# A macaron block on one core: feed-forward tiles in pairs, bias rows in f32r, and own orders for the late steps

## The chip, the cores and the metric

The kernel runs on one core of a Trainium2 chip. The metric is the device time of one execution in microseconds (us), the median of several runs. All inputs start in the chip's main memory and the output ends there.

## The reference

The input is `x` of 4 batches x 512 tokens x 128 channels. The block is a macaron: half a feed-forward, an attention-like layer, half a feed-forward.

```python
x = x + 0.5 * ffn(layernorm(x))
x = x + attn(layernorm(x))
x = x + 0.5 * ffn(layernorm(x))
```

`ffn` is a mixture of 8 experts that is computed densely: each expert has a first layer 128 to 512 with gelu and a second layer 512 to 128, and the outputs are summed with weights that are zero for all but the two best experts of a token (`combine`). `attn` normalizes, projects to a branch `z`, a gated branch, keys `K` and values `V`; a causal convolution of four taps with silu gives `x_conv`, from which gates and queries are projected, with bias rows `in_proj_b` and `gate_b`. Keys and queries are divided by their norms. Then a recurrence runs over the 512 tokens of a batch, for 16 heads:

```python
Sd = rotate_and_decay(S, ct, st)                 # 2 x 16 state
pred = einsum('bhsd,bhd->bhs', Sd, kt)
S = Sd + bt * (vt - pred)[..., None] * kt[:, :, None, :]
```

The states are read with the queries, projected, normalized in groups over all 512 tokens of a batch (group norm), multiplied by silu of `z`, joined with `D_param * x_conv` and projected out.

## The kernel before

The 512 tokens of a batch are cut in 4 parts of 128, and a chunk is one part of all 4 batches: 512 columns. A software pipeline of seven steps, s = -2 to 4, runs the chunks through the layers. In step s these run side by side: the first feed-forward of chunk s+2 (`ffn`, steps -2 to 1), the projections, convolution, gates, keys and queries of chunk s+1 (`ahead`, steps -1 to 2), the recurrence of chunk s (`rec`, steps 0 to 3), and the output of chunk s-1 (`prev`, steps 1 to 4). Behind the steps follow the group norm and output projection of batch 0, and then four second feed-forwards, one for each batch (`ffn2`, a loop of three and a last one written out), in which the group norm and output projection of the next batch are woven in.

On TensorE (PE) a feed-forward has 32 tiles. An *up* is three f32r matmuls of 128x512 into one of four PSUM banks `h_ps` (high and low halves of input and weights, L882 to L884). ScalarE (ACT) takes it with gelu into one of four buffers `hb` (`hidden`, L561). A *down* is four fp32 matmuls of 128x128 into `y_ps` (L922); each shows as two records. After four downs VectorE (DVE) adds the expert's output with its weight to the sum (`combine`, L1275). The tile's down comes `LAG` = 3 slots after its up. A buffer of `hb` is free again when the down four tiles before is done (`hid_used`).

The order on each engine is written out by hand: `step(s)` on each of PE, ACT and DVE runs over slots `q` of 0 to 34, and each slot first lists the small jobs that have their place there and then an up and a down (PE) or a hidden tile (ACT); DVE lists its jobs between the combines. A job on PE that goes through the two banks `m_ps` takes them in turn in the order of the table `SLOT`. Semaphores carry the waits between the engines.

The names that matter below. The router: `route` (logits on PE), the exponent `pexp` (ACT, L544), the choice of two experts (DVE, up to `comb`, L1264), `weights_T` (L903, transposes of `comb` on PE) and `bias2`. In `keys` and `gates` a one-row matmul of an fp32 row of ones with the bias opens each sum (L975, L983). ACT's functions need tables: `table(...)` loads one (L534, ACT_TABLE_LOAD), and each of ACT's pieces of attention ends by loading the gelu table again. `att_norms` (L1304) sums squares of keys and queries, ACT makes them reciprocal roots (`n`, L678), `att_inverse` uses them. `att_band` (L1450 to L1460) makes the products of decays and dots, `att_solve` (L1469, L1471) solves blocks, `segment` (L1480 to L1483) is an eighth of the scan. `out_turn` makes `ret`, PE transposes it, `out_back` (L1524) copies the transpose `retT`, and `out_of` projects it (L1041, two jobs `o0` and `o1`, L734 on ACT). `gn_stats` (L1641 to L1654), with two tiny matmuls `gn_mean` (L1152) and `gn_var` (L1156), is the group norm's statistics.

Of the kernel before, what the change touches and what calls it, by code (L numbers as in the profile page):

```python
# [20 lines left out]
ALU = mybir.AluOpType  # L21
# [42 lines left out]
NROW = _lay(ROWS, [("b_kv", DI + 2 * H), ("gate_b", NG * H), ("log_dt", H), ("freq", H), ("rev", E)])  # L64
NCONST = 4
# [9 lines left out]
LAG = 3  # L75
# [32 lines left out]
def macaron(nc, x, cols_d, rows_d, const_d, wr_d, w1_d, w2_d, b2_d, win_d, gw_d, qw_d, ro_d, ow_d, out):  # L108
    with ExitStack() as ctx:
# [11 lines left out]
        rows = sb("rows", [P, NROW])  # L121
# [20 lines left out]
        def row(name):  # L142
            return rows[:, ROWS[name][0]:ROWS[name][1]]
# [45 lines left out]
        gk, xk, qs = (sb(n, [P, B, 2, H, HD]) for n in ("gk", "xk", "qs"))  # L189
        kTt = w1s[:].rearrange("p a (b t) -> p (a b) t", t=P)  # L190
# [39 lines left out]
        r2 = sb("r2", [P, NB, BLK])  # L230
# [20 lines left out]
        exp_ls_ready = sem("exp_ls_ready")  # L251
        dve_stat, dve_stat2, dve_ffn, dve_mid, dve_rec, dve_back, dve_gn = (sem(f"dve_{n}") for n in ("stat", "stat2", "ffn", "mid", "rec", "back", "gn"))
# [43 lines left out]
        def next_of(s):  # L296
            return -2 <= s < NT - 3

        SLOT = [
# [7 lines left out]
            (7, [("o1", "o")], lambda s: rec_of(s - 1)),  # L307
# [5 lines left out]
            (10, [("z0", "z"), ("z1", "z")], ahead_of),  # L313
# [11 lines left out]
            (27, [("theta", "theta")], ahead_of),  # L325
# [3 lines left out]
        PLAN = [(-3, "turnx", "turnx")] + [(s, nm, e) for s in STEPS for _, part, on in SLOT if on(s) for nm, e in part]  # L329
# [34 lines left out]
        def _(sp):  # L364
# [8 lines left out]
            for dst, src in ((const, const_d), (wr32, wr_d), (rows, rows_d.partition_broadcast(P)), (cols, cols_d), (b2, b2_d)):  # L373
                sp.dma_start(dst[:], src).then_inc(ld_par, 16)
            for e in range(2):
                sp.dma_start(w1s[:, e, :], w1_d[e]).then_inc(ld_w1[e], 16)
            sp.dma_start(w2[:], w2_d.rearrange("e (c p) d -> p e c d", p=P)).then_inc(ld_w2, 16)
# [44 lines left out]
        def _(pool):  # L422
# [31 lines left out]
            for i in range(CC * KS):  # L454
                nc.gpsimd.tensor_scalar(cw[:, i], ident, col("conv_w", i), None, ALU.mult).then_inc(cw_ready, 1)
            for hh in range(2):
# [73 lines left out]
        def _(act):  # L530
            act.sem_inc(gelu_done, HBANKS)

            def table(name):
                nc.scalar.preload_act_table_set(name)  # L534
# [145 lines left out]
            def magnitude(s):  # L680
# [7 lines left out]
                table(GELU)  # L688

            def decays(s):  # L690
# [11 lines left out]
                table(GELU)  # L702

            def drive(s):
# [5 lines left out]
                table(GELU)  # L710

            def turning(s):
# [6 lines left out]
                table(GELU)  # L719
# [11 lines left out]
            def out_of(s, c):  # L731
                job_full(act, f"o{c}", s)
                t = s - 1
                nc.scalar.activation(yT[:, c, :, t * P:(t + 1) * P], bank(f"o{c}", s)[:].rearrange("p (b t) -> p b t", b=B),  # L734
                                     ACT.Copy).then_inc(FREE["o"], 1)

            def step(s):

                prev, rec, ahead, ffn, nxt = rec_of(s - 1), rec_of(s), ahead_of(s), ffn_of(s), next_of(s)
                if ahead:  # L740
                    ch.start(s + 1)
                for q in range(NSLOT):
                    if q == 1:
                        if prev:
                            starts(s - 1, 1)
                        if rec:
# [12 lines left out]
                    if q == 7:  # L759
                        if prev:  # L760
                            out_of(s, 0)
                        if prev:
                            out_of(s, 1)
# [5 lines left out]
                    if q == 9:  # L769
                        if ahead:  # L770
                            branch_in(s)
                        if ahead:
# [3 lines left out]
                            table(GELU)  # L776
                    if q == 11:
# [36 lines left out]
                    if q == 24:  # L814
# [5 lines left out]
                    if q == 30:  # L820
                        if ahead:
                            turning(s)
                        if ahead:
                            doubled(s, xk, xk_ready)
# [3 lines left out]
                    if q == 32:  # L828
                        if ahead:
                            dots_out(s, 0)  # L830
                    if q == 34:
# [36 lines left out]

            gn_affine(0)
# [6 lines left out]
        def _(pe):  # L876
# [160 lines left out]
            def out_of(s, c):  # L1037
                pe.wait_ge(FREE["retT"], s)
                o = job(f"o{c}", s)
                for b in range(B):  # L1040
                    ins = nc.tensor.matmul(o[:, b * P:(b + 1) * P], ro[:, b, c * P:(c + 1) * P], retT[:], start=True, stop=True)  # L1041
                ins.then_inc(m_full, 1)

            def step(s):

                prev, rec, ahead, ffn, nxt, n = rec_of(s - 1), rec_of(s), ahead_of(s), ffn_of(s), next_of(s), s + 2
                for q in range(NSLOT):
# [16 lines left out]
                    if q == 7:  # L1064
# [4 lines left out]
                        if prev:  # L1069
                            out_of(s, 1)  # L1070
# [13 lines left out]
                    if q == 10:  # L1084
                        if ahead:
                            branch(s, 0, "z")
                    if q == 11:
# [28 lines left out]
                    if q == 27:  # L1116
                        if ahead:
                            logs(s)
                        if ahead:
# [7 lines left out]
                    if ffn:  # L1127
# [6 lines left out]
                        if q >= LAG:  # L1134
                            if s == -2 and q == LAG:
                                pe.wait_ge(ld_w2, 16)
                            down(n, q - LAG)
# [5 lines left out]
            for s in STEPS:  # L1143
                if s == -1:
                    pe.wait_ge(ld_win, 8 * 16)
                step(s)
            wait_freed(pe, "o0", NT)
            wait_freed(pe, "o1", NT)

            def gn_mean(b):  # L1150
                pe.wait_ge(gmean_in, b + 1)
                nc.tensor.matmul(mps[1][:, 0:CC], gmean, gmn_in[:], start=True, stop=True).then_inc(gmean_ps, 1)  # L1152

            def gn_var(b):
# [596 lines left out]
```

## Time and profile before

| | |
|---|---|
| median of 3 runs | 839.36 us (834.62 to 839.57) |
| the profiled execution's own time | 840.65 us |
| its span in the trace | 838.8 us |
| busy: PE, DVE, ACT, POOL | 669.6, 464.1, 411.4, 80.7 us |
| downs on PE (L922) | 276.1 us, 2048 records |
| gelu on ACT (L561) | 172.5 us, 256 tiles |
| table loads on ACT (L534) | 88.5 us, 69 loads |

The durations below are from the profiled execution; its own time is 1.3 us above the median. The stages in its span: step -2 up to 72.5, step -1 to 163, step 0 to 277.7, step 1 to 401, step 2 to 500, step 3 to 561, step 4 and the first group norm to 588.8, and the four second feed-forwards to the end, some 62.5 each. PE is busy 80% of the span, but not evenly: nearly full in steps -2 and -1 and in the second feed-forwards, and below half in steps 2 and 3.

### The profile page before, as it was taken

To read this page: it belongs to the slowest core of one execution; us is meant where nothing else is said; L and a number is where in the kernel's file an instruction comes from. 1 tells how busy PE (TensorE), PEld (TensorE's weight loads), DVE (VectorE), ACT (ScalarE), POOL (GpSimd) and SP (SyncE) were. 2 spreads that over 40 slices of the span, in tenths; PEclk is the share of its full clock that TensorE was granted. 3 is DMA by queue.
4 is the path that set the end of the run, shared out by engine and by line. 5 is a ranking of instruction groups with operands and counts; after the bars stand their busy time and mean duration, and the time that the engine had idled before them with its cause. 6 is when DMAs were issued, how large, how long until landed. Compare 5 with 4: busy or idle time off the path is not lost.

```text
span 838.8 us, 11483 instructions
## 1 busy us (share of the span) xinstructions
PE 669.6 (80%) x3960; PEld 551.4 (66%) x3960; DVE 464.1 (55%) x1631; ACT 411.4 (49%) x679; POOL 80.7 (10%) x107
## 2 busy tenths in 40 slices
PE   4999999999986699996596135013989989989998
PEld 3999688776884476883444104003879879879897
DVE  2324217776599666499984998873333432433412
ACT  3645549874685374685455624001433533533542
POOL 2254001210011200010200200001000000000000
PEclk9999999999998799998797567555799999989999
DMA  6120100001000000000000001001000100100000
GB/s 194 45 64 1 38 1 14 1 5 35 14 1 1 0 1 27 13 1 0 2 25 14 0 0 38 0 0 38 2 1 1 50 0 0 50 0 0 13 2 13
DMA packets 17678, 14.74 MB, mean 18 GB/s; under 512 B 1240, under 2 KB 14304, under 8 KB 17632
## 3 DMA queue, kind: packets, MB, share of 16 engines
q1 hardware_dynamic: 17632, 14.16, 5.8%
q8 instruction: 25, 0.41, 0.2%
q14 instruction: 21, 0.17, 0.1%
HBM read 9.96 MB, written 4.19 MB: 17 GB/s over the span
## 4 chain that ended last, share of the span: by engine, by line
PE 32%; DVE 17%; issue 2%; ACT 2%; POOL 0%; DVEq 0%; ACTq 0%
PE y_ps L922 13%; PE h_ps L882 4%; PE h_ps L884 3%; PE h_ps L883 3%; DVE pr L1480 2%; DVE pr L1482 2%; DVE X L1483 2%; DVE cb L1481 2%; PE m_ps L945 2%; DVE prod L1382 1%; PE m_ps L1162 1%; PE m_ps L969 1%; DVE qT L1498 1%; PE m_ps L1041 1%; DVE rL L1500 1%
## 5 line engine op out<-in xcount | busy, mean ns | idle before, releaser
L922 PEld LDWEIGHTS y_ps<-w,hb 128*128 128x128 f32 x2048 | 273.3, 196 | 36.9 <-issue 8.6
L922 PE MATMUL y_ps<-w,hb 128*128 128x128 f32 x2048 | 276.1, 280 | 6.8 <-ACT hb L561 6.1
L561 ACT ACTIVATE hb<-h_ps,cols 128x512 f32<-128x512 f32 x256 | 172.5, 687 | 197.2 <-PE h_ps L884 195.9
L1275 DVE SCALAR_TENSOR_TENSOR acc<-y_ps,comb,acc 128x128 f32<-128x128 f32 x240 | 67.5, 344 | 153.5 <-PE y_ps L922 152.5
L882 PE MATMUL h_ps<-xh,w1h 128*128 128x512 f32 x256 | 129.2, 505 | 5.8 <-DVE xl L1239 5.8
L884 PE MATMUL h_ps<-xl,w1h 128*128 128x512 f32 x256 | 105.0, 410 | 0.0
L883 PE MATMUL h_ps<-xh,w1l 128*128 128x512 f32 x256 | 104.8, 409 | 0.0
L534 ACT ACT_TABLE_LOAD x69 | 88.5, 1283 | 2.0 <-PEq L1743 0.8
L884 PEld LDWEIGHTS h_ps<-xl,w1h 128*128 128x128 f32 x256 | 50.6, 198 | 12.4
L882 PEld LDWEIGHTS h_ps<-xh,w1h 128*128 128x128 f32 x256 | 51.3, 200 | 10.1 <-DVE xl L1239 4.8
L883 PEld LDWEIGHTS h_ps<-xh,w1l 128*128 128x128 f32 x256 | 51.5, 201 | 2.5 <-issue 1.4
L1054 PE MATMUL m_ps<-const,rL 128*128 128x128 f32 x4 | 1.9, 476 | 61.0 <-DVE rL L1502 61.0
L1034 PE MATMUL m_ps<-prod,hsel 128*32 128x512 f32 x64 | 22.8, 851 | 27.5 <-DVE prod L1382 27.5
L1054 PEld LDWEIGHTS m_ps<-const,rL 128*128 128x128 f32 x4 | 0.7, 182 | 62.2 <-DVE rL L1502 62.2
L1480 DVE TENSOR_TENSOR pr<-X,G 128x68 f32<-128x68 f32 x128 | 37.9, 296 | 4.6 <-DVE G L1471 0.3
L1482 DVE TENSOR_TENSOR pr<-X,cb 128x80 f32<-128x80 f32 x128 | 35.2, 275 | 4.4
L1304 DVE TENSOR_REDUCE n<-prod 128x128 f32<-128x2048 f32 x4 | 9.1, 2286 | 46.4 <-ACT prod L660 46.4
L1483 DVE TENSOR_REDUCE X<-pr 128x16 f32<-128x80 f32 x128 | 30.5, 238 | 4.4
L1481 DVE TENSOR_REDUCE cb<-pr 128x4 f32<-128x68 f32 x128 | 28.7, 225 | 4.4
L1034 PEld LDWEIGHTS m_ps<-prod,hsel 128*32 128x32 f32 x64 | 4.0, 134 | 38.3 <-DVE prod L1382 30.3
L969 PE MATMUL m_ps<-xg,cw 128*128 128x512 f32 x64 | 28.5, 597 | 0.0
L601 ACT ACTIVATE xnT<-X 128x256 f32<-128x256 f32 x8 | 5.4, 676 | 41.7 <-DVEq L1487 41.7
(282 smaller groups left out, 900.7 us busy)
## 6 DMA issues: line engine op xcount, KB each, us to landing
w1s<-in_w SPq DMA_DIRECT2D x8, 256.0 KB, 3.3
gated<-zt SPq DMA_DIRECT2D x4, 512.0 KB, 3.5
gk<-gated SPq DMA_DIRECT2D x4, 512.0 KB, 4.8
xin<-in_x SPq DMA_DIRECT2D x4, 256.0 KB, 2.9
residual<-rs SPq DMA_DIRECT2D x4, 256.0 KB, 2.3
rs<-residual SPq DMA_DIRECT2D x4, 256.0 KB, 4.9
out_x<-xr SPq DMA_DIRECT2D x4, 256.0 KB, 2.3
win<-in_win SPq DMA_DIRECT2D x1, 400.0 KB, 3.3
```

Of the source, the lines that this page charges most:

```text
L534: nc.scalar.preload_act_table_set(name)
L561: nc.scalar.activation(hb[:, q % HBUF, :], hbank(n, q)[:], ACT.Gelu, bias=col("b1", q)).then_inc(gelu_done, 1)
L882: nc.tensor.matmul(o, wh_, xh_, start=True, stop=False)
L883: nc.tensor.matmul(o, wl_, xh_, start=False, stop=False)
L884: return nc.tensor.matmul(o, wh_, xl_, start=False, stop=True)
L922: ins = nc.tensor.matmul(yps[e % YBANKS][:, b * D:(b + 1) * D], hb[:, q % HBUF, b * P:(b + 1) * P], w2[:, e, hc, :], start=(hc == 0 and b ...
L969: ins = nc.tensor.matmul(o[:].rearrange("p (b t) -> p b t", b=B), cw[:, c * KS + j], xg[:, c, :, j:j + P], start=(j == 0), stop=(j == KS - 1))
L1275: ins = V.scalar_tensor_tensor(dst[:, b, :], yps[e % YBANKS][:, b * D:(b + 1) * D], comb[:, b, e:e + 1], acc[:, b, :], ALU.mult, ALU.add)
L1480: ch.link(V.tensor_tensor(pr1[:], X[:, n, :, BLK].unsqueeze(1).broadcast_to([P, BLK, W1E]), G[:, n], ALU.mult))
L1481: ch.link(V.tensor_reduce(cb[:, n, 0:BLK], pr1[:], AX, ALU.add))
L1482: ch.link(V.tensor_tensor(pr2[:], X[:, n, 0:HD, :], cb[:, n, :].unsqueeze(1).broadcast_to([P, HD, BLK + 1]), ALU.mult))
L1483: ins = V.tensor_reduce(X[:, (n + 1) % NB, 0:HD, BLK], pr2[:], AX, ALU.add)
```

## The change

It has six parts.

1. The bias rows are used as f32r. The rows are loaded to 64 partitions; six GpSimd (POOL) operations in the prologue make `brow`, with the rounded row in partition 0 and the rest of it in partition 32, and `two`, which picks these two. `keys` and `gates` open their sums with one f32r matmul of `two` and `brow`.
2. The steps s >= 2, which have no feed-forward, get their own order on PE, ACT and DVE (`bare`, table `BARE`). ACT doesn't load the gelu table again in them (`hidden_table`), and `table` leaves out a load of the table that is there.
3. `LAG` becomes 4, and ups and downs go in pairs: at each even slot two ups and then two downs. The places of the router, `weights_T`, `bias2` and of ACT's router that are counted from `LAG` move by one slot.
4. The steps with a feed-forward get another order in places: on DVE `att_read(s, 0)` goes behind `combine` 3, `att_decay` behind segment 4, `att_angle` ahead of `combine` 6, `att_frame` ahead of the second `att_bands`, and `out_turn` and `out_back` ahead of `router`; on PE `z` goes right behind the convolution and `o1` and `theta` three slots later.
5. `out_of` groups its two jobs by pairs of batches rather than by channel halves, and the statistics of batch 0 start when the first job is out. Their two sums go to a bank of `h_ps`.
6. `r2` shares its memory with `dots`.

The core of the diff:

```diff
-LAG = 3
+LAG = 4
...
+            pool.wait_ge(ld_bias, 16)
+            pick = raw[:, 512:512 + P]
+            nc.gpsimd.memset(pick, 0.0).then_inc(brow_ready, 1)
+            nc.gpsimd.tensor_copy(brow[:], raw[:, 0:NBIAS]).then_inc(brow_ready, 1)
...
+                nc.gpsimd.memset(pick[i:i + 1], 1.0).then_inc(brow_ready, 1)
...
+            nc.gpsimd.tensor_tensor(brow[32:33, :], raw[32:33, 0:NBIAS], brow[32:33, :].bitcast(F32), ALU.subtract).then_inc(brow_ready, 1)
...
+            nc.gpsimd.tensor_copy(two[:], pick).then_inc(brow_ready, 1)
...
             def table(name):
-                nc.scalar.preload_act_table_set(name)
+                if loaded[0] != name:
+                    nc.scalar.preload_act_table_set(name)
+                    loaded[0] = name
+
+            def hidden_table(s):
+                if s < 2:
+                    table(GELU)
...
-                nc.tensor.matmul(o[:, 0:DI + 2 * H], tri[0:1, :], row("b_kv")[0:1, :], start=True, stop=False)
+                nc.tensor.matmul(o[:, 0:DI + 2 * H], two[:], bias_row("b_kv"), start=True, stop=False)
...
-                    nc.tensor.matmul(part, tri[0:1, :], row("gate_b")[0:1, :], start=True, stop=False)
+                    nc.tensor.matmul(part, two[:], bias_row("gate_b"), start=True, stop=False)
...
-                    if q < E * HC:
-                        up(n, q)
-                    if q >= LAG:
-                        down(n, q - LAG)
+                    if q % 2 == 0 and q <= E * HC + 2:
+                        if q < E * HC:
+                            up(n, q)
+                            up(n, q + 1)
+                        if q >= 4:
+                            down(n, q - 4)
+                            down(n, q - 3)
...
-                for b in range(B):
-                    ins = nc.tensor.matmul(o[:, b * P:(b + 1) * P], ro[:, b, c * P:(c + 1) * P], retT[:], start=True, stop=True)
+                for j in range(2):
+                    for k in range(CC):
+                        at_ = (j * CC + k) * P
+                        ins = nc.tensor.matmul(o[:, at_:at_ + P], ro[:, 2 * c + j, k * P:(k + 1) * P], retT[:], start=True, stop=True)
...
+                if prev:
+                    out_back(s - 1)
+                if rec:
+                    att_band(s)
+                    att_solve(s)
```

How it moves instructions is shown at three places. PE in the loop of the second feed-forwards, around the two small matmuls of the next batch's group norm (from `gmn_in` and from `gsq`), before:

```order
L922 MATMUL y_ps<-w,hb 128x128 [waits gelu_done]
L922 MATMUL y_ps<-w,hb 128x128 x3
L1151 REGISTER_ALU
L1152 MATMUL m_ps<-gmn_in,const 128x2 [waits gmean_in]
L882 MATMUL h_ps<-xh,w1h 128x512 [waits gelu_done]
L883 MATMUL h_ps<-xh,w1l 128x512
L884 MATMUL h_ps<-xl,w1h 128x512
L918 REGISTER_ALU
L920 REGISTER_ALU [waits gelu_done]
L922 MATMUL y_ps<-w,hb 128x128 [waits combined]
L922 MATMUL y_ps<-w,hb 128x128 x3
L1156 MATMUL m_ps<-gsq,const 128x2 [waits gvar_in]
```

and now:

```order
L1064 MATMUL y_ps<-w,hb 128x128 [waits gelu_done]
L1064 MATMUL y_ps<-w,hb 128x128 x3
L1064 MATMUL y_ps<-w,hb 128x128 [waits gelu_done]
L1064 MATMUL y_ps<-w,hb 128x128 x3
L1370 REGISTER_ALU
L1371 MATMUL m_ps<-gmn_in,const 128x2 [waits gmean_in]
L1375 MATMUL m_ps<-gsq,const 128x2 [waits gvar_in]
L1054 REGISTER_ALU
L1024 MATMUL h_ps<-xh,w1h 128x512 [waits gelu_done]
```

An up and a down stood between the two matmuls; now they follow one another.

ACT at the head of the second feed-forward of the last batch, written out behind the loop (`hb<-h_ps` is a hidden tile, `pexp` the router's exponent, `combT` the router's weights), before:

```order
L561 ACTIVATE hb<-h_ps,cols 128x512 [waits hid_used,mm1_done] x4
L534 ACT_TABLE_LOAD
L544 ACTIVATE pexp<-lg 128x32 [waits lmax_done]
L534 ACT_TABLE_LOAD
L561 ACTIVATE hb<-h_ps,cols 128x512 [waits hid_used,mm1_done] x3
L552 ACTIVATE combT<-m_ps 8x512 [waits combT_psum]
L561 ACTIVATE hb<-h_ps,cols 128x512 [waits hid_used,mm1_done] x25
```

and now:

```order
L615 ACTIVATE hb<-h_ps,cols 128x512 [waits hid_used,mm1_done] x5
L583 ACT_TABLE_LOAD
L598 ACTIVATE pexp<-lg 128x32 [waits lmax_done]
L583 ACT_TABLE_LOAD
L615 ACTIVATE hb<-h_ps,cols 128x512 [waits hid_used,mm1_done] x3
L606 ACTIVATE combT<-m_ps 8x512 [waits combT_psum]
L615 ACTIVATE hb<-h_ps,cols 128x512 [waits hid_used,mm1_done] x24
```

The router stands behind five hidden tiles rather than four; the fifth is the first to use a buffer of `hb` again.

DVE at the start of the recurrence in step s=3 (`dn`, `qd`, `d` and `dots` are the band products, `prod<-G,dots` the start of the solve), before:

```order
L1450 TENSOR_TENSOR dn<-mL 128x96 [waits pq_ready,mL_ready]
L1451 TENSOR_TENSOR qd<-xn,mL 128x32x3
L1452 TENSOR_TENSOR d<-mL 128x64
L1453 TENSOR_TENSOR dots<-xn,dn 128x32x3 [waits dve_rec]
L1454 TENSOR_TENSOR dn<-d,mL 128x64
L1455 TENSOR_TENSOR qd<-xn,d 128x32x2
L1456 TENSOR_TENSOR d<-d,mL 128x32
L1457 TENSOR_TENSOR dots<-xn,dn 128x32x2 [waits dve_rec]
L1458 TENSOR_TENSOR qd<-xn,d 128x32
L1459 TENSOR_TENSOR dn<-d,mL 128x32
L1460 TENSOR_TENSOR dots<-xn,dn 128x32 [waits dve_rec]
L1524 COPY retT<-m_ps 128x128 [waits m_full,dve_rec]
```

and now:

```order
L1743 TENSOR_TENSOR ret<-det,cc_ 128x64 [waits dve_back]
L1744 TENSOR_TENSOR ret<-ssn,rdet 128x64 [waits dve_back]
L1748 COPY retT<-m_ps 128x128 [waits m_full]
L1674 TENSOR_TENSOR dn<-mL 128x96 [waits pq_ready,mL_ready]
L1675 TENSOR_TENSOR qd<-xn,mL 128x32x3
L1676 TENSOR_TENSOR d<-mL 128x64
```

The copy of `retT` stood behind the band products and now stands ahead of them.

## Rows read from the trace of the kernel before

**Rows 1.** Windows: from:to, length, busy us of PE, PEld, DVE, ACT, POOL, clock, DMA.

```profile
222.70:276.30 53.60, 42.55 (x273) 34.88 (x271) 49.23 (x171) 35.94 (x57) 5.76 (x3) 0.90 0.02 6
455.30:499.70 44.40, 13.01 (x40) 5.58 (x40) 41.06 (x144) 21.51 (x33) 5.75 (x3) 0.58 0.02 6
```

**Rows 2.** Timeline, VectorE: start, us, operation, [idle before <-releaser].

```profile
222.70 2.29 DVE L1304 TENSOR_REDUCE n<-prod 128x128 f32<-128x2048 f32 x1 [8.19 <-ACT prod L660]
...
451.91 2.29 DVE L1304 TENSOR_REDUCE n<-prod 128x128 f32<-128x2048 f32 x1 [11.49 <-ACT prod L660]
```

**Rows 3.** Timeline, TensorE, ups and downs in the second feed-forwards.

```profile
641.30 1.05 PE L922 MATMUL y_ps<-w,hb 128*128 128x128 f32 x8
642.11 0.48 PE L882 MATMUL h_ps<-xh,w1h 128*128 128x512 f32 x1
...
642.88 1.05 PE L922 MATMUL y_ps<-w,hb 128*128 128x128 f32 x8
...
651.26 3.73 PE L922 MATMUL y_ps<-w,hb 128*128 128x128 f32 x32
...
655.54 0.39 PE L882 MATMUL h_ps<-xh,w1h 128*128 128x512 f32 x1
...
656.24 0.40 PE L882 MATMUL h_ps<-xh,w1h 128*128 128x512 f32 x1
```

**Rows 4.** Timeline, TensorE, one-row bias matmuls and what follows them.

```profile
101.49 0.75 PE L975 MATMUL m_ps<-rows,const 1*128 1x288 f32 x2
102.16 0.75 PE L976 MATMUL m_ps<-win,xnT 128*128 128x288 f32 x2
...
108.97 0.47 PE L983 MATMUL m_ps<-rows,const 1*128 1x112 f32 x2
109.37 0.70 PE L985 MATMUL m_ps<-gw,xc 128*128 128x112 f32 x4
...
438.72 1.32 PE L975 MATMUL m_ps<-rows,const 1*128 1x288 f32 x2
439.98 1.33 PE L976 MATMUL m_ps<-win,xnT 128*128 128x288 f32 x2
```

**Rows 5.** Timeline, TensorE, two waits in step s=1.

```profile
283.76 0.47 PE L1054 MATMUL m_ps<-const,rL 128*128 128x128 f32 x1 [5.09 <-DVE rL L1502]
...
301.10 2.02 PE L1041 MATMUL m_ps<-retT,ro 128*128 128x128 f32 x16 [1.30 <-DVE retT L1524]
```

**Rows 6.** Timeline, ScalarE, the reciprocal norms in step s=0.

```profile
228.99 0.29 ACT L678 ACTIVATE n<-n 128x128 f32<-128x128 f32 x1
```

**Rows 7.** Timeline, ScalarE, two table loads in step s=2.

```profile
469.01 2.57 ACT L534 ACT_TABLE_LOAD   x2
```

**Rows 8.** Timeline, VectorE, first band product and `retT` in step s=3.

```profile
505.76 0.25 DVE L1450 TENSOR_TENSOR dn<-mL 128x96 f32<-128x96 f32 x1
...
509.34 0.29 DVE L1524 COPY retT<-m_ps 128x128 f32<-128x128 f32 x1 [1.59 <-PE m_ps L1063]
```

**Rows 9.** Timeline, ScalarE and VectorE, start of the first group norm.

```profile
566.92 0.60 ACT L734 ACTIVATE yT<-m_ps 128x512 f32<-128x512 f32 x1 [8.43 <-PE m_ps L1041]
...
569.26 1.29 DVE L1641 BATCH_NORM_STATS2 gst<-yT 128x6 f32<-128x512 f32 x2 [4.50 <-ACT yT L734]
```

**Rows 10.** Timeline, TensorE and ScalarE, head of the second feed-forward of batch 1.

```profile
658.97 1.05 PE L922 MATMUL y_ps<-w,hb 128*128 128x128 f32 x8
...
659.17 0.69 ACT L561 ACTIVATE hb<-h_ps,cols 128x512 f32<-128x512 f32 x1 [1.35 <-PE h_ps L884]
...
665.03 0.60 PE L903 MATMUL m_ps<-const,comb 128*8 128x128 f32 x4 [0.24 <-DVE comb L1264]
```

**Rows 11.** Timeline, TensorE and VectorE, group norm inside a second feed-forward.

```profile
614.39 0.38 PE L1152 MATMUL m_ps<-gmn_in,const 128*128 128x2 f32 x2 [3.20 <-DVE gmn_in L1647]
...
615.40 0.16 DVE L1652 TENSOR_TENSOR gsq<-gdm,gmv 128x2 f32<-128x2 f32 x1
```

**Rows 12.** Windows, the stretch of low granted clock behind rows 11.

```profile
615.20:618.60 3.40, 3.40 (x14) 3.11 (x13) 0.48 (x3) 0.69 (x1) 0.42 (x2) 0.51 0.00 0
```

More of the change, by code:

```diff
@@ L120, in macaron @@
         cols = sb("cols", [P, NCOL])
-        rows = sb("rows", [P, NROW])
+        rows = sb("rows", [P, NROW - NBIAS])
+        brow = sb("brow", [64, NBIAS], F32R)
+        two = sb("two", [64, P], F32R)
         const = sb("const", [P, NCONST, P])
@@ L328, in macaron @@
         NSLOT = E * HC + LAG
-        PLAN = [(-3, "turnx", "turnx")] + [(s, nm, e) for s in STEPS for _, part, on in SLOT if on(s) for nm, e in part]
+        PLAN = [(-3, "turnx", "turnx")] + [(s, nm, e) for s in STEPS for _, part, on in (FULL if s < 2 else BARE) if on(s) for nm, e in part]
         PAT = {(s, nm): i for i, (s, nm, _) in enumerate(PLAN)}
@@ L830, in step @@
                             dots_out(s, 0)
+                        if ahead:
+                            doubled(s, xk, xk_ready)
                     if q == 34:
@@ L867, in ffn2 @@
                     hidden(b + NT, q)
+            table(GELU)
             gn_affine(0)
@@ L1524, in out_back, with segment, bare @@
                 V.tensor_copy(retT[:], bank("retT", t + 1)[:, 0:P]).then_inc(FREE["retT"], 1)
+            def segment(t, i):
+                att_scan(t, range(i * NB // SEGMENTS, (i + 1) * NB // SEGMENTS))
+            def bare(s, n, m, prev, rec, ahead):
+                if prev:
+                    segment(s - 1, 7)
+                if ahead:
+                    combine(n - 1, 7)
+                    att_head(n - 1)
+                if prev:
+                    att_read(s - 1, 1)
+                    out_turn(s - 1)
+                if ahead:
+                    att_norm(m)
+                if prev:
+                    out_back(s - 1)
+                if rec:
+                    att_band(s)
+                    att_solve(s)
+                    segment(s, 0)
+                    att_back(s)
+                    segment(s, 1)
+                    segment(s, 2)
+                    segment(s, 3)
+                if ahead:
+                    att_norms(m)
+                    att_skip(m)
+                if rec:
+                    att_read(s, 0)
+                if ahead:
+                    att_inverse(m)
+                    att_rates(m)
+                if rec:
+                    segment(s, 4)
+                if ahead:
+                    att_decay(m)
+                    att_turn(m)
+                    att_loss(m)
+                if rec:
+                    segment(s, 5)
+                if ahead:
+                    att_bands(m, 0)
+                    att_angle(m)
+                    att_inputs(m)
+                if rec:
+                    segment(s, 6)
+                if ahead:
+                    att_bands(m, 1)
+                    att_frame(m)
             def step(s):
@@ L1529, in step @@
                 m, n = s + 1, s + 2
-                def segment(t, i):
-                    att_scan(t, range(i * NB // SEGMENTS, (i + 1) * NB // SEGMENTS))
+                if s >= 2:
+                    bare(s, n, m, prev, rec, ahead)
+                    return
                 if prev:
@@ L1596, in step @@
                 if ahead:
+                    att_decay(m)
                     att_turn(m)
```

288 lines of the change are left out of this document (241 added, 47 removed).

## The prediction

> **What bounds the kernel now.** I read the trace stage by stage, since no engine limits all of it. The views in order: the busy windows, to see which engine fills a stretch; the waits, to see which one ends last; then the timeline of single engines around each place that the change touches.
>
> The windows [rows 1] show VectorE busy 49.23 of 53.60 us in the second half of step s=0 and 41.06 of 44.40 us in that of s=2: what is left there are gaps between small dependent operations, so only VectorE's own order counts in those halves. The halves begin with VectorE waiting for ScalarE, which waits for TensorE's queries: 8.19 us at 222.70 and 11.49 us at 451.91 [rows 2]. So the first halves belong to TensorE, and whatever shortens TensorE there moves the whole step. (s=1 repeats s=0.) Steps -2 and -1 and the four second feed-forwards are TensorE alternating up and down, with short waits that part 5 takes up.
>
> **Part 1: two up, then two down.** The question is what a seam between an up (three matmuls into one bank) and a down costs. Alternating, an up-down pair takes 642.88 - 641.30 = 1.58 us: 0.81 from the first matmul of the down to the next up, 0.77 for the up [rows 3]. Ups in a run take 656.24 - 655.54 = 0.70. Downs in a run: the group of 32 records lasts 3.73 and a group of 8 lasts 1.05, so three further downs cost 2.68, or 0.893 each [rows 3]. 0.70 + 0.893 = 1.593: the up is 0.07 dearer behind a down, and the down 0.08 cheaper behind an up. What pairing saves at one seam it loses inside the pair. Term: **0**, with bounds of about 0 and 128 pairs x 0.09.
>
> **Part 2: bias rows as f32r.** A one-row bias matmul of keys and values takes 102.16 - 101.49 = 0.67 us, one of the gates 109.37 - 108.97 = 0.40 [rows 4]; there are four of each in every step from -1 to 2. No row has the new form at these widths; the nearest is a third of an up, 0.70 / 3 = 0.23 for 512 columns [rows 3], so the new ones lie between 0 and 0.23. I take 0.20 and 0.15: 4 x 0.47 + 4 x 0.25 = 2.9 us a step, in the half that TensorE bounds. In s=2 two of the four key biases ran on the slow clock, 439.98 - 438.72 = 1.26 each [rows 4]; there I take 0.40 for the new form and get 2 x 0.47 + 2 x 0.86 + 4 x 0.25 = 3.7. Sum 3 x 2.9 + 3.7 = **-12.4** (bounds -10 and -17). The preparation on GpSimd and its DMA run while the first feed-forward computes and are first needed in step -1: nothing.
>
> **Part 3: orders in s=-1 to 2.** In s=0 and s=1 one up more runs ahead of the middle of the step: +0.7 each. In s=1 two waits of TensorE disappear behind moved work: it waits 5.09 us for `rL` and 1.30 for `retT` [rows 5]; an up that now runs inside the first and the second wait gone give -2.0. The reciprocal norms are new in the way: VectorE's `att_inverse` had a combine and a read between itself and the norms; now it comes right after them. ScalarE finishes `n` at 228.99 + 0.29 = 229.3 [rows 6], VectorE finishes its sums at 222.70 + 2.29, about 225.2 with the next small operation [rows 2], and so has only the other small work to fill 4.1 us. I put 0.9 on s=0 and 1.9 on s=1, estimates within 0 and 4.1. The two downs instead of one behind the last dots: +0.5 each. In s=-1 one down less (0.89, by [rows 3]) stands ahead of the transposes of the router's weights, and ScalarE's table loads meet a slightly earlier TensorE: +1.75 together, an estimate with bounds of 0 and 3. Sum for the orders: 1.4 - 2.0 + 2.8 + 1.0 + 1.75 = **+5.0**. In s=2, of 13 table loads 7 remain; two loads in a row take 2.57, 1.28 each [rows 7], so ScalarE gets 7.7 us. But VectorE fills that half, with no wait for ScalarE in it [rows 1], so I count nothing, and +0.5 for the order.
>
> The Trainium skill (ScalarE: Activation LUTs, What ACT_TABLE_LOAD costs) puts a switch at about 2.66 us, a load of 1.28 and a drain of about 1.38. The row agrees on the load, and two back to back show no drain. By the page the six loads would give ScalarE 16 us rather than 7.7; the sum would be the same.
>
> **Part 4: s=3 and the first group norm.** In s=3 VectorE finishes the band products at 509.34 - 1.59 = 507.75, waits 1.59 for `retT`, copies it, and starts the solve [rows 8]. TensorE gives `retT` at the same time as now, since it stands behind the same 16 transposes. The change puts the copy ahead of the band products, which began at 505.76; they now start after the copy: 507.75 - 505.76 = **+2.0**, all on the chain, as the recurrence is alone there. Against this, the statistics of batch 0 no longer wait for the second output bank: ScalarE's first copy ends at 566.92 + 0.60 = 567.52, and the statistics start at 569.26 [rows 9]: **-1.7**.
>
> **Part 5: the second feed-forwards.** This is what decides. ScalarE now does hidden tile 4 ahead of the router. Its target buffer is one of four, so it waits for down 0. Before, the router's table load followed hidden tile 3, which ended at 659.17 + 0.69 = 659.86, 0.89 us after down 0 began at 658.97 [rows 10]. That tile had only up 3 to wait for, which stood alone between the logits and the start of down 0, and 0.20 of delay (659.17 - 658.97). Now up 4, up 5 and down 0 stand between the logits and the tile's start: one up and one down more, 0.70 + 0.89 = 1.59 by [rows 3]. So the router starts 1.59 later. TensorE reaches the transposes `comb` no later than before: four ups and four downs lie between in both. Its wait there was 0.24 [rows 10] and becomes 1.83: 4 x 1.59 = **+6.4**.
>
> The two group-norm matmuls also come together. TensorE waits 3.20 for the means at 614.39; then an up and a down ran while VectorE worked out `gsq`, ready at 615.40 + 0.16 = 615.56 and with the handover about 615.6 [rows 11]. Now TensorE stands from 614.6 to 615.6: +1.0, in three batches: **+3.0**. The 3.20 itself stays, since down 7 stands directly ahead in both.
>
> After each such wait the clock falls: 615.2 to 618.6 runs at 0.51 granted, at 1.2 GHz instead of 2.4 [rows 12]; there are three such stretches, the last about twice as long. A stretch of 3.4 us at half clock costs 1.7. Longer waits can draw them out or add one. Bounds: 0 and, with one more stretch after each of the four router waits and the three others doubled, 7 x 1.7 = 12; I take **+2.5**, near the low end because the router waits of 1.83 are shorter than the 3.2 that fell.
>
> **Sum.** -12.4 + 5.0 + 0.5 + 2.0 - 1.7 + 6.4 + 3.0 + 2.5 = +5.3 against the profiled execution's 840.65, so 846.0. That execution lies 1.3 above the median of 839.36, so in terms of a median **845 us**. By the two 1% bounds, about what a measurement of this kernel can tell from no change (831.0 and 847.8), that is no change, on the slow side.
>
> **Rivals.**
>
> *Slower: the clock.* Place: the heads of the four second feed-forwards and the group norms inside three of them. If a wait of 1.8 suffices to let the clock fall, each router wait brings a stretch like the one at 615.2, and the waits of 3.2 + 1.0 bring longer ones: up to 9.5 more than I counted, 845 + 9.5 = 854. It decides if the granted clock after the router's transposes is near 0.5. For it: each of the three waits of 3.20 was followed by such a stretch [rows 11, 12]. Against it: those waits are nearly twice as long as the new ones of 1.83. 
>
> *Not slower: the seam.* If a second down behind a first costs 0.81 like one behind an up, each pair saves the 0.09 that an up behind a down shows over one in a run. About 112 of the 128 pairs lie where TensorE bounds: 10 us, 845 - 10 = 835. Against it stands the run of 32 records [rows 3], which is one run only and sits at the end of a feed-forward.
>
> *Not slower: ScalarE counts in s=2.* If the 7.7 us of loads lie on the chain, 845 - 8 = 837. Against it: VectorE's 41.06 of 44.40 [rows 1].
>
> *The new waits don't appear:* the router may finish in time because ScalarE finds the logits' exponent waiting, or the order in the loop differs from what I read. Without part 5 the sum is 5.3 - 11.9 = -6.6, or 833.
>
> **Chances.** Forecast 0.45, clock 0.20, seam 0.15, loads 0.08, no new waits 0.12. The range takes the cases at 833 and 854 with the bounds of part 2: **832 to 856**, which leaves out 2 in 10. Faster by over 1% needs two of the gains together or the low bound of part 2 with one: 0.17. Slower by over 1% is the clock and the upper third of my forecast: 0.35. Between them 0.48.
>
> **What would show it.** Right, if the wait of the `comb` transposes rises from 0.24 to about 1.8 in each batch; if the second group-norm matmul waits about 1.0; if the bias matmuls drop below 0.25; if the solve of s=3 starts 2 us later relative to `ret`; if the pair of two ups and two downs takes 3.2. Wrong, if that pair takes 3.1 or less, if the half clock appears at the heads of the second feed-forwards, or if the halves that VectorE fills change in length by more than 3 us.

## The result: slower, beyond the range

The changed kernel takes 857.34 us in the median of 4 runs (851.26 to 859.44), against 839.47 of before in the same runs: a ratio of 1.0222, with a 95% interval of 1.0177 to 1.0268. I had forecast 845 and a range of 832 to 856. The profiled execution has a span of 857.6 us; that of before is 838.8, so there are 18.8 us to find. The stages below come from one traced execution of each kernel, and executions of one kernel lie up to 11 us apart.

Two marks cut both traces alike: the sum of squares on VectorE, `n<-prod`, which opens the second half of a step, and ScalarE's copy `mL`, with which a recurrence starts. Timeline of the changed kernel, VectorE and ScalarE, the marks of step s=-1 (in the kernel before they stand at 121.60 and 164.47):

```profile
120.33 2.29 DVE L1528 TENSOR_REDUCE n<-prod 128x128 f32<-128x2048 f32 x1 [15.38 <-ACT prod L714]
...
168.70 0.59 ACT L623 ACTIVATE mL<-m_ps 128x512 f32<-128x512 f32 x1
```

The same marks in every trace give lengths of stages, in us. The last two columns are runs described below: the changed kernel with single tiles, and the kernel before with the f32r bias rows alone.

| stage | before | after | difference | predicted | single tiles | bias rows alone |
|---|---|---|---|---|---|---|
| s=-2 and first half of s=-1 | 121.6 | 120.3 | -1.3 | -2.9 | 118.2 | 118.0 |
| second half of s=-1 | 42.9 | 48.4 | +5.5 | +1.75 | 42.5 | 44.5 |
| s=0, first half | 58.2 | 56.0 | -2.2 | -2.2 | 54.8 | 54.6 |
| s=0, second half | 61.1 | 63.2 | +2.1 | +1.4 | 61.8 | 61.1 |
| s=1, first half | 65.2 | 63.3 | -1.9 | -4.2 | 62.2 | 62.0 |
| s=1, second half | 59.0 | 63.8 | +4.8 | +2.4 | 60.8 | 59.0 |
| s=2, first half | 43.9 | 44.9 | +1.0 | -3.7 | 44.8 | 40.5 |
| s=2, second half | 52.0 | 52.1 | +0.1 | +0.5 | 52.2 | 52.0 |
| s=3, up to the first statistics | 65.4 | 65.4 | 0.0 | +0.3 | 65.4 | 65.3 |
| first group norm and second feed-forwards | 269.5 | 280.2 | +10.7 | +11.9 | 270.2 | 267.6 |

A second sum tells what the slow clock takes: over windows of 1 us, TensorE's busy time times what its granted clock lacks of full speed. It is 45.7 us before and 52.7 after, so 7 of the 18.8 us are clock; the rest is read below as waits, which end at other places in each stage.

### The second feed-forwards

Timeline of TensorE in the changed kernel, batch 1: the `comb` transposes, the two group-norm matmuls, and two ups one slot apart. They answer to [rows 10] and [rows 11]:

```profile
679.45 0.60 PE L1045 MATMUL m_ps<-const,comb 128*8 128x128 f32 x4 [1.87 <-DVE comb L1488]
...
690.89 0.59 PE L1371 MATMUL m_ps<-gmn_in,const 128*128 128x2 f32 x2 [3.20 <-DVE gmn_in L1920]
692.32 0.59 PE L1375 MATMUL m_ps<-gsq,const 128*128 128x2 f32 x2 [0.84 <-DVE gsq L1925]
...
698.04 0.48 PE L1024 MATMUL h_ps<-xh,w1h 128*128 128x512 f32 x1
...
701.22 0.48 PE L1024 MATMUL h_ps<-xh,w1h 128*128 128x512 f32 x1
```

The wait for `comb` went from 0.24 to 1.87 (I had 1.83), the second matmul waits 0.84 (1.0), the first 3.20 as before. Two ups and two downs take 701.22 - 698.04 = 3.18, twice the 1.59 of one pair before [rows 3]. The waits went as worked out. The clock did not: in batch 0 the transposes waited 1.98, and the stretch behind them ran at half clock, 0.51. Behind the waits of 1.87 in the other three batches the granted clock was 1.00. Window of the changed kernel, batch 0 (columns as in [rows 1]):

```profile
612.10:615.40 3.30, 3.30 (x11) 2.72 (x10) 0.00 (x0) 0.59 (x1) 0.00 (x0) 0.51 0.00 0
```

### The second half of s=-1

TensorE in the changed kernel, and then in the kernel before, with the waits of that half:

```profile
142.77 0.50 PE L1024 MATMUL h_ps<-xh,w1h 128*128 128x512 f32 x1 [1.19 <-ACT hb L615]
...
148.46 0.50 PE L1024 MATMUL h_ps<-xh,w1h 128*128 128x512 f32 x1 [1.79 <-ACT hb L615]
...
161.37 3.60 PE L1176 MATMUL m_ps<-prod,hsel 128*32 128x512 f32 x8 [2.69 <-DVE prod L1606]
```

```profile
146.90 1.16 PE L922 MATMUL y_ps<-w,hb 128*128 128x128 f32 x8 [1.35 <-ACT hb L561]
...
158.62 1.16 PE L922 MATMUL y_ps<-w,hb 128*128 128x128 f32 x8 [1.25 <-ACT hb L561]
159.70 1.92 PE L1034 MATMUL m_ps<-prod,hsel 128*32 128x512 f32 x8
```

Before, two waits of 2.6 in all; now three of 5.7. Behind the last the dots (L1034, now L1176) run at half clock, 3.60 rather than 1.92, and one down more (0.9) stands between them and the next step: 3.1 + 1.7 + 0.9 = 5.7, for a growth of 5.5. (The half clock does not come with pairs alone: `bias` and `room3` below have 1.6 and 1.7 us of it in this half with single tiles.)

### The second half of s=1

VectorE and TensorE in the changed kernel:

```profile
358.23 0.23 DVE L1586 TENSOR_SCALAR n<-n 128x128 f32<-128x128 f32 x1 [2.63 <-ACT n L732]
...
380.47 0.23 DVE L1596 SCALAR_TENSOR_TENSOR bp<-lane,g 128x64 f32<-128x64 f32 x1 [1.16 <-ACT tail L755]
...
402.76 3.63 PE L1176 MATMUL m_ps<-prod,hsel 128*32 128x512 f32 x8 [7.51 <-DVE prod L1606]
...
408.79 1.13 DVE L1499 SCALAR_TENSOR_TENSOR acc<-y_ps,comb,acc 128x128 f32<-128x128 f32 x4 [1.75 <-PE y_ps L1064]
```

The wait for the norms is there (2.63 where I had put 1.9), a second one of 1.16 for ScalarE that I had not seen, and a third of 1.75 for the last downs. None of the three is in the kernel before. TensorE stands 7.51 us before the last dots, which then run at half clock (3.63); before it stood 3.61 there, and the dots took 3.31.

### The profile page after: what moved, and what is told of

It is laid out like the page before. It is cut to its first block, busy times and chain, and to the rows that moved or that the text cites. A ratio compares the mean times of both kernels' runs of the same rounds, so it can differ in the third digit from the quotient of the medians.

```text
span 857.6 us, 11406 instructions
## 1 busy us (share of the span) xinstructions
PE 668.8 (78%) x3928; PEld 549.8 (64%) x3928; DVE 465.7 (54%) x1631; ACT 402.5 (47%) x673; POOL 82.7 (10%) x113
## 4 chain that ended last, share of the span: by engine, by line
PE 32%; DVE 17%; issue 2%; ACT 2%; POOL 0%; DVEq 0%; ACTq 0%
PE y_ps L1064 13%; PE h_ps L1024 4%; PE h_ps L1026 4%; PE h_ps L1025 3%; DVE pr L1704 2%; DVE pr L1706 2%; DVE X L1707 2%; DVE cb L1705 1%; PE m_ps L1087 1%; PE m_ps L1381 1%; DVE prod L1606 1%; PE m_ps L1111 1%; DVE qT L1722 1%; DVE rL L1724 1%; PE m_ps L1185 1%
## 5 line engine op out<-in xcount | busy, mean ns | idle before, releaser
L1064 PEld LDWEIGHTS y_ps<-w,hb 128*128 128x128 f32 x2048 | 256.8, 198 | 19.1 <-issue 8.3
L1064 PE MATMUL y_ps<-w,hb 128*128 128x128 f32 x2048 | 258.0, 282 | 0.0
L1024 PE MATMUL h_ps<-xh,w1h 128*128 128x512 f32 x256 | 118.3, 462 | 14.9 <-ACT hb L615 11.3
L1176 PE MATMUL m_ps<-prod,hsel 128*32 128x512 f32 x64 | 25.4, 935 | 34.2 <-DVE prod L1606 34.2
L1176 PEld LDWEIGHTS m_ps<-prod,hsel 128*32 128x32 f32 x64 | 4.2, 144 | 46.2 <-DVE prod L1606 37.1
L1492 DVE TENSOR_TENSOR acc<-xin,m_ps 128x512 f32<-128x512 f32 x8 | 5.5, 687 | 37.9 <-PE m_ps L1050 37.9
```

What stands on the lines that cost most here:

```text
L1024: nc.tensor.matmul(o, wh_, xh_, start=True, stop=False)
L1064: ins = nc.tensor.matmul(yps[e % YBANKS][:, b * D:(b + 1) * D], hb[:, q % HBUF, b * P:(b + 1) * P], w2[:, e, hc, :], start=(hc == 0 and b ...
```

## The experiments

Two theories at the start. **A**: the pairs cost in the steps with a feed-forward too, not just in the second feed-forwards. **B**: outside the second feed-forwards the new orders are the cause.

### Single tiles in the changed kernel (`single`)

```diff
-LAG = 4
+LAG = 3
-  up(n, q); up(n, q + 1); down(n, q - 4); down(n, q - 3)   # at even q
+  up(n, q); down(n, q - LAG)                               # at every q
```

> The changed kernel with one up and one down in turn again and LAG = 3; all the rest of the change stays. Theory A (pairing is the cause, in the second feed-forwards and also in the steps with a feed-forward, where an up that waits for a PSUM bank now holds back two downs): the 10.7 us of the second feed-forwards and about 4 us of steps -1 to 1 come back, 857.3 to 841 or 843. Theory B (outside the second feed-forwards the new orders of VectorE and TensorE are the cause): only the 10.7 come back, 846 to 848. In the trace: the comb transposes wait 0.2 again, and by A the second half of step -1 is 43 to 45 us long, by B 48.

Measured: 832.62 us, ratio 0.9921 (0.9889 to 0.9953): below both expectations. All of the slowdown and more goes with the pairs and the places tied to them: 857.3 - 832.6 = 24.7. By the table above 10.0 lie in the second feed-forwards, 5.9 in the second half of s=-1, 2.1 ahead of it, 2.6 in s=0 and 4.1 in s=1. So in this kernel the pairs cost in the steps with a feed-forward too, and more than theory A had.

### Pairs alone in the kernel before (`pair`)

```diff
-LAG = 3
+LAG = 4
+  up(n, q); up(n, q + 1); down(n, q - 4); down(n, q - 3)   # at even q
```

> The kernel before with ups and downs in pairs and LAG = 4 alone (router and its weights move by one slot with it). Theory A: 839.5 + 10.7 + about 4 = 853 to 856. Theory B: 839.5 + 10.7 = 849 to 851. A third theory, that pairs save the seam and the other parts of the change lost it: 830 to 840.

Measured: 855.72 us, ratio 1.0213 (1.0132 to 1.0294). The second half of s=-1 is 48.1 long and the last stage 280.3, as in the changed kernel, with VectorE's order of before: so the new orders are not what lengthens these two.

It is otherwise in s=0 and s=1. There this run is no longer than the kernel before (58.0 and 60.8, 62.8 and 58.6, against 58.2 and 61.1, 65.2 and 59.0), and VectorE has none of the three waits shown for s=1. So the 2.6 and 4.1 us that pairs cost in these steps of the changed kernel need the new order as well. The medians agree: pairs cost 18.7 us here and 24.7 there. The new order without pairs (`single`) has a wait of 1.9 for the norms and +1.8 in the second half of s=1.

### The bias rows alone (`bias`)

```diff
-matmul(o, tri[0:1, :], row("b_kv")[0:1, :], ...)
+matmul(o, two[:], bias_row("b_kv"), ...)
```

> The kernel before with the bias rows as f32r alone (and the shared r2 that makes room). As predicted: 2.9 us in each of three steps and 3.7 in the fourth, 827. By the spacing in the changed trace (0.33 rather than 0.67 for keys, 0.21 to 0.25 rather than 0.40 for gates) 2.0 us a step, and where the step s=2 gives it back to the slow clock 6 to 8 in all: 832 to 834. If the steps are not bound by TensorE there: 838 to 840.

Measured: 825.87 us, ratio 0.9843 (0.9773 to 0.9913), 11.1 us under the 837.0 of its runs: nearer to the prediction's term of 12.4 than to my revision. But not by the prediction's way. TensorE in this run, from s=2, with the new form and its follower, which answers to [rows 4]:

```profile
424.05 0.39 PE L996 MATMUL m_ps<-brow,two 64*128 64x288 f32 x1
424.38 0.75 PE L997 MATMUL m_ps<-win,xnT 128*128 128x288 f32 x2
...
427.83 0.32 PE L1004 MATMUL m_ps<-brow,two 64*128 64x112 f32 x1
428.08 0.70 PE L1006 MATMUL m_ps<-gw,xc 128*128 128x112 f32 x4
```

A bias costs 0.33 rather than the 0.20 that I took, and one of the gates 0.25 rather than 0.15: 4 x 0.34 + 4 x 0.15 = 2.0 us a step, not 2.9. The rest came from elsewhere: 3.2 of the 3.4 us that s=2's first half lost are less slow clock (7.4 to 4.2), and the first halves of s=0 and s=1 lost 1.7 and 0.9 less to it. That the sum came out near the prediction is luck.

### The router early, the second matmul late (`early`)

```diff
-  if q == LAG + 1:            # ScalarE, second feed-forwards
+  if q == LAG:
       table(LOGEXP); router(b + NT); table(GELU)
-  if more and q == GN_AT + 1: # TensorE
+  if more and q == GN_AT + 2:
       gn_var(b + 1)
```

> The changed kernel with two moves inside the second feed-forwards alone: ScalarE's router ahead of hidden tile 4 again, and the second group-norm matmul behind the next pair of ups and downs. Both theories: the wait of the comb transposes falls from 1.9 to about 0.2 and that of the second matmul from 0.84 to 0, 4 x 1.6 + 3 x 0.84 = 9 us less, 847 to 850. If the waits are not what costs there (a slow clock or the pairs themselves are), it stays over 854.

Measured: 840.97 us, ratio 1.0035 (0.9996 to 1.0073), 16 us less than the changed kernel where I expected 9. The two waits are gone; of the 15.3 us by which the last stage fell (280.2 to 264.9), 4.5 are slow clock (14.7 to 10.2) and the rest waits. So the two waits bring both: this takes back all that pairs cost in the second feed-forwards (270.2 with single tiles).

### Downs ahead of ups, on top of `early` (`downs`)

```diff
-  up(n, q); up(n, q + 1); down(n, q - 4); down(n, q - 3)
+  down(n, q - 4); down(n, q - 3); up(n, q); up(n, q + 1)
```

> The run 'early' (841.0) with the two downs ahead of the two ups in each pair, so that an up that waits for its PSUM bank holds back no down that could run. Theory A (in the steps with a feed-forward the ups of a pair block ready downs): the second half of s=-1 shrinks from 48.4 to 43 or 44, and s=0 and s=1 by 1 to 4, 831 to 835. Rival (pairs are too coarse in any order, since the last dots wait behind two downs): 838 to 842.

Measured: 833.01 us, ratio 0.9928 (0.9903 to 0.9953). The time fell into the expected range for another reason: the second half of s=-1 is still 48.0, with waits of 1.14 and 1.60 for a hidden tile, now ahead of downs. The 8 us came from the last stage (264.9 to 257.9), where the two ups now fill part of the 3.20 wait (1.9 remain), and from slow clock in s=2. That ups hold back downs is refuted.

### ScalarE's room to run ahead (`room3`)

What is left is the room that ScalarE has. With single tiles a hidden tile can start when its up is done and is needed by its down, three pairs of 1.59 later, less its own 0.69: 4.1 us. In pairs it must wait for the down four tiles before, which ends behind both ups, and it is needed by the up four tiles later, which uses its PSUM bank, after one down and a slot of 3.18: 0.89 + 3.18 - 0.69 = 3.4. These are estimates from the rows. ScalarE's trace shows the change: the hidden tile ahead of the same table load in s=-1, in the changed kernel and then in the kernel before, is released by a down (`y_ps`) rather than by its up (`h_ps`):

```profile
136.89 0.69 ACT L615 ACTIVATE hb<-h_ps,cols 128x512 f32<-128x512 f32 x1 [1.12 <-PE y_ps L1064]
```

```profile
136.75 0.69 ACT L561 ACTIVATE hb<-h_ps,cols 128x512 f32<-128x512 f32 x1 [0.91 <-PE h_ps L884]
```

A cluster of ScalarE's small functions between two tables takes 3.2 to 3.7 in this half (two loads of 1.28 [rows 7] and what stands between them), and one with three loads 4.4. This run takes away room without pairs.

```diff
-  act.wait_ge(hid_used, n * (E * HC) + q + 1)
+  act.wait_ge(hid_used, n * (E * HC) + q + 1 + (1 if type(n) is int and n == 1 and q >= 20 else 0))
```

> The kernel with the f32r bias rows alone (single tiles, 825.9), where for tiles 20 to 31 of step s=-1 ScalarE must wait for the down three tiles before rather than four, so that it can run less far ahead; no work is added, no order changed. Theory A2 (pairs cost step s=-1 because ScalarE's room to run ahead shrinks from 4.1 to about 3.3 us, less than its clusters of table loads take): the second half of s=-1 grows from 44.5 to 47 or 48.5 with new waits of TensorE for hidden tiles at 142 to 148, the rest unchanged, 828 to 830. Rival (the pairs themselves are too coarse, the late dots behind two downs): 44 to 45 there, 826.

Measured: 829.90 us, ratio 0.9877 (0.9837 to 0.9917). The second half of s=-1 grew from 44.5 to 46.2, less than theory A2 had and more than its rival. Waits of TensorE in 118 to 170 us, first this run, then the one with the bias rows alone (engine, line, waited for: us in total, times, longest):

```profile
PE y_ps L943 <- ACT hb L582: 4.1, 3, 2.1
```

```profile
PE y_ps L943 <- ACT hb L582: 2.6, 2, 1.3
```

The waits for hidden tiles grow by 1.5, without a pair. So the room does cost, but 1.7 of the 5.9 that the pairs cost there. The rest (late dots, one more down behind them) was read from the trace and not tried apart.

The same run shows something else. Its step s=2 has the same instructions in the same order as the run with the bias rows alone, but its first half took 44.8 rather than 40.5, with 10.4 us of slow clock rather than 4.2. So the growth in s=2, 40.5 to 44.8 with single tiles, can't be charged to the own order of that step.

### The orders, one by one

Own orders of s >= 2 on top of the bias rows (`bare`):

```diff
+  if s >= 2:
+      bare(s, prev, rec, ahead); return     # on PE, ACT and DVE
```

> The kernel before with the f32r bias rows and, of the rest of the change, only the own orders of the steps without a feed-forward (with the table loads that they leave out). As predicted: 0 in step s=2 and +2.0 at the solve of s=3, 825.9 + 2 = 828. If the denser order of TensorE in s=2 lets its clock fall earlier, as the trace of the run with single tiles has it (10.5 us lost to the slow clock in the first half of s=2 against 4.2): 4.3 us more, 830 to 833. If ScalarE's six table loads counted: 818 to 822.

Measured: 828.91 us, ratio 0.9862 (0.9801 to 0.9924). The solve of s=3 costs what the prediction said: up to the first statistics 67.3 us against 65.3. The second half of s=2 is 52.2 against 52.0, though six table loads are gone: ScalarE's time does not count there. The first half of s=2 took 42.4, with 7.2 us of slow clock: between the two values that were expected.

New order of the steps with a feed-forward, on top of the bias rows (`orders`):

```diff
+  att_read(s, 0) behind combine(n, 3); att_decay behind segment(s, 4)
+  att_angle ahead of combine(n, 6); att_frame ahead of att_bands(m, 1)
+  out_turn, out_back ahead of router
```

> The kernel before with the f32r bias rows and only the new order of the steps with a feed-forward (reads behind combine 3, bands behind frame, theta and z and o1 moved). As predicted +0.9 in s=0 and +1.9 in s=1 and a little at their ends: 825.9 + 3 to 5 = 829 to 831. By the stages of the run with single tiles: -2 in the second half of s=-1, +2 in that of s=1, so 826. If moving work into TensorE's waits at the head of s=1 pays: 822 to 824.

Measured: 830.76 us, ratio 0.9887 (0.983 to 0.9944). The second half of s=1 grows by 2.1 (61.1 against 59.0), with the wait of 1.9 for the norms that I had put. That of s=-1 shrinks by 2.0 (42.5 against 44.5), but 1.6 of it is a slow stretch that the run with the bias rows alone has there and this one has not. s=3 grows by 1.5; `out_back` now stands ahead of the band products there too.

### What remains when the losses are left out (`mix`, `late`, `best`)

The kernel before with the bias rows and what paid (`mix`):

```diff
+  pairs of batches in out_of; single tiles in the first feed-forwards,
+  pairs in the second, with the router at tile 4 and gn_var behind the next pair
```

> The kernel before with the f32r bias rows, the regrouped output of the pairs of batches (statistics of batch 0 earlier), and pairs of ups and downs with ScalarE's router ahead of tile 4 in the second feed-forwards alone; single tiles in the first ones. If pairs in the second feed-forwards save clock loss as in 'early' (264.9 us against 267.6 with the f32r rows alone) and the regrouping its 1.7: 825.9 - 2.7 - 1.7 = 821 to 822. If pairs are neutral there: 824 to 826.

Measured: 820.31 us, ratio 0.9762 (0.9706 to 0.9819). Up to the first statistics 63.7 us against 65.3: the regrouping is worth about the 1.7 that I had.

The 3.20 waits in the second feed-forwards were in the kernel before already. `late` moves the whole group norm of the next batch two slots later, with single tiles and the regrouped output:

```diff
-GN_AT = 11
+GN_AT = 13
```

> The kernel before with the f32r bias rows and the regrouped output (single tiles), and the group norm inside the second feed-forwards two slots later, so that an up and a down and another pair of them stand between down 7 and the first small matmul. If the three waits of 3.2 are the cause of the slow clock behind them: the 9.6 us of waits go and the clock loss in the second feed-forwards falls from 11 to under 5; 825.9 - 1.7 - 9.6 - 6 = 808 to 812. If the slow clock comes on its own: the waits go, the loss stays, 814 to 816. If the later group norm makes the next batch's projection late: over 818.

Measured: 808.13 us, ratio 0.9626 (0.9575 to 0.9677). Windows of the last stage, first the bias rows alone, then this run (from:to, length, busy us of PE, PEld, DVE, ACT, POOL, clock, DMA):

```profile
557.10:824.70 267.60, 239.23 (x1600) 217.61 (x1600) 88.18 (x332) 106.51 (x153) 8.85 (x16) 0.93 0.05 13
```

```profile
555.80:807.40 251.60, 233.88 (x1606) 212.77 (x1604) 87.88 (x332) 106.94 (x154) 8.85 (x16) 0.96 0.05 14
```

The stage is 16.0 us shorter. TensorE's idle time falls by 28.4 - 17.7 = 10.7, the three waits with what hung on them, and its busy time by 5.4 for the same instructions, since the clock loss falls from 11.1 to 4.9. The slow stretches go with the waits; the regrouped output is not the cause, since `mix` has it too, with the three waits of 3.2 left, and lost 10.8 to the clock in this stage.

With pairs, downs first, in the second feed-forwards on top of that (`best`):

```diff
+  down(n, q - 4); down(n, q - 3); up(n, q); up(n, q + 1)    # second feed-forwards alone
```

> As 'mix' (820.3), with the downs ahead of the ups in the pairs of the second feed-forwards and the group norm two slots later there. If pairs with an early router still save there (257.9 us in 'downs' against 265.4 in 'mix') and the later group norm takes away the waits of 3.2: 805 to 811. If single tiles are as good once the waits are gone, equal to 'late' within 3 us.

Measured: 806.87 us, ratio 0.9598 (0.9548 to 0.9647), the fastest run, but within 1.3 us of `late`: with the waits gone, pairs and single tiles are alike.

## Why the prediction was wrong, step by step

**Part 1, pairs, term 0: the step that failed.** The seam was read right: 3.18 us for two ups and two downs, no gain and no loss. But I took the seam for the whole cost of pairs on TensorE, and put nothing for the waits between TensorE and ScalarE that they bring outside the second feed-forwards; part 3 had 1.4 + 1.0 + 1.75 = 4.2 for what they move. In the changed kernel the pairs cost 24.7 us: 10.0 in the second feed-forwards, where part 5 had 11.9, and 14.7 outside. Of these, 8.0 lie up to the end of s=-1 and come with the order of before as well (7.7 in `pair`); 6.7 lie in s=0 and s=1 and come only together with the new order.

For s=-1 one cause is shown: ScalarE must follow TensorE more closely. The trace of before had the place: TensorE waits 1.35 for a hidden tile in s=-1 behind a cluster of table loads, so the room was used up already there. That is 1.7 of 5.9 us (`room3`); the other 4.2, and the 2.1 ahead of that half, have no tested cause.

The stages add up to +18.8 where I had +5.3. Of the 13.5 between, the pairs make 14.7 - 4.2 - 1.9 = 8.6, and the first half of s=2 makes 4.7, which single tiles have too (44.8).

**Part 2, bias rows, -12.4.** Alone they gave -11.1, but my price of the new form was too low (0.33 and 0.25 measured, 0.20 and 0.15 taken; 2.0 us a step). In the changed kernel s=2 ran with 10.4 us of slow clock where before had 7.4, and its -3.7 became +1.0. The bias matmuls did not drop below 0.25 either, as they were to if the step was right.

**Part 3, orders, +5.0.** The norms' wait in s=1 was right for the order alone: 1.9 in `single` and `orders`. With pairs it is 2.63, and the waits of 1.16 for ScalarE's `tail` and 1.75 for the last downs were not seen. So a half that VectorE fills grew by 4.8, beyond the 3 that I had named as a sign of being wrong. The +1.75 for s=-1 was in truth +5.5, and that by the pairs. My -2.0 at the head of s=1 did not show: that half shrank by 1.9, where the bias rows alone give 3.2 (65.2 to 62.0).

**Part 4, +2.0 and -1.7.** Both held, by `bare` (67.3 against 65.3) and `mix`. In the changed kernel `retT` is copied at 517.29 and the solve starts at 519.51 (timeline, VectorE), past the band products, where before the solve followed the copy at once (at 509.60, with the copy at 509.34 [rows 8]):

```profile
517.29 0.29 DVE L1748 COPY retT<-m_ps 128x128 f32<-128x128 f32 x1 [3.28 <-PE m_ps L1203]
...
519.51 1.86 DVE L1693 TENSOR_TENSOR prod<-G,dots 128x1632 f32<-128x1632 f32 x1
```

**Part 5, +11.9.** Measured +10.7, with the waits that it named (1.87 and 0.84). Of its terms the clock was too high: 0.8 rather than 2.5.

**The rivals.** The clock rival had the right sign and nearly the time (854), but mostly the wrong place. Its mark, the half clock behind the router's transposes, showed in one batch of four, and in the last stage the loss rose by 0.8 in all (13.9 to 14.7), since the first group norm lost less than before. The clock fell more in the second halves of s=-1, s=0 and s=1 (+1.6, +2.7, +3.4) and in the first half of s=2 (+3.0). The Trainium skill (TensorE: Matmul & The Clock Gate, Loop structure matters more than you think) says that long DMA waits between matmuls let the clock fall; `late` agrees for waits on another engine, with 11.1 us of loss falling to 4.9 when the 3.2 us waits go. The seam rival fell with the 3.18. The rival of table loads in s=2 fell with `bare` (52.2 against 52.0). That the new waits don't appear fell with the 1.87.

**What stays open.** Some 70% of what pairs cost in the second half of s=-1 was not taken apart, nor how pairs and the new order work together in s=0 and s=1. Why the clock in s=2 falls more in one trace than in another with the same instructions there is not known.

## What to carry to other kernels

When tiles are grouped, count the room of the engine in between, from when a tile can start to when it is needed, and hold it against the longest thing that this engine does elsewhere: equal work per group says nothing about it. Here that accounts for 1.7 us of the loss; the larger part came from small jobs whose places moved with the groups (10.0 in the second feed-forwards, all of it back when two jobs moved). A wait of TensorE is dearer than its length where a slow stretch follows. So look first for waits that a different slot would fill: here the dearest ones (3 x 3.2 us and their clock) were in the kernel all along, and moving the next batch's group norm by two slots was worth 16.0 us, more than all that the parts of the change gained (11.1 and 1.7).

## What the runs showed of the hardware

A small f32r matmul among fp32 ones costs more than its columns: 0.33 us for 288 columns, where an f32r matmul of 512 columns in a row of its kind takes 0.23 [rows 3]. It resembles the first matmul of an up behind a down, which takes longer too; the cause was not tried.

The clock loss of one and the same stretch of instructions differs from trace to trace: 4.2, 7.2 and 10.4 us in the first half of s=2 in `bias`, `late` and `room3`, whose instructions there are the same but for the grouping of the output in `late`. Whether the kernel or the execution makes the difference is not shown: the six executions of `room3` took 825.75 to 834.91 us, with mean granted clocks of 0.893 and 0.883 at the two ends, and the trace is of the slowest. A difference of 3 or 4 us in such a stretch is no verdict on its order.

A wait of like length brings a slow stretch in one place and not in another. In `bias` TensorE waits 1.35 us for a hidden tile in s=-1 and then runs at 0.50 from 144 to 147 us; in the kernel before the same wait of 1.35, at the same instruction, is followed by none. The router's wait of 1.98 was followed by half clock in the changed kernel, and the three of 1.87 were not.
